# The last stage of a four-layer graph network: square root and normalisation on ScalarE, gathers alone on GpSimd, eight PSUM accumulators, longer lags

### Which function is being tuned?

```python
# x: (10000, 512), W_conv: (512, 128), W_lin: (128, 512), all float32
def _gcn_conv(x, edge_index, W_conv, b_conv):
    ...
    norm = deg_inv_sqrt[row] * deg_inv_sqrt[col]
    h = x @ W_conv
    msg = h[row] * norm[:, None]
    out = jax.ops.segment_sum(msg, col, num_segments=N)
    return out + b_conv
h = _gcn_conv(x, edge_index, W_conv, b_conv)
return h @ W_lin + b_lin
...
x = _layernorm(x + _L3_gnn_ref(x, edge_index, ...), axis=-1)   # (x - mean) / sqrt(var + 1e-5)
```

### What was edited?

ScalarE takes the square root (VectorE inverts it and multiplies the mean into an offset) and writes the normalised tile; the sum is written into the state in place of a buffer of four tiles; GpSimd keeps index copies, now one for four tiles, and the gathers; PSUM accumulators go from two and two to four and four; the buffers of the turned sums and of the output go from two to four; lags grow.

```diff
@@ -1623,17 +1623,21 @@
 
         with ExitStack() as s:
             ws = sb(s, "wls", [HID, D])
-            slotidx = sb(s, "n4_idx", [P, G // 2, FIELDS], I32)
+            slotidx = sb(s, "n4_idx", [P, 2, 2, FIELDS], I32)
             gA = sb(s, "n4_gA", [P, G, HID])
             gB = sb(s, "n4_gB", [P, G // 2, HID])
             hs = sb(s, "n4_hs", [P, G, HID])
             ohA = sb(s, "n4_ohA", [P, G, P])
             ohB = sb(s, "n4_ohB", [P, G // 2, P])
-            aT = sb(s, "n4_aT", [HID, 2, P])
-            xo = sb(s, "n4_xo", [P, 2, D])
-            ln = Norm(s, "n4", Q)
-            psA = [ps(s, f"n4_psA{i}") for i in range(2)]
-            psO = [ps(s, f"n4_psO{i}") for i in range(2)]
+            aT = sb(s, "n4_aT", [HID, Q, P])
+            xo = sb(s, "n4_xo", [P, Q, D])
+            st = sb(s, "n4_st", [P, G, 6])
+            mv = sb(s, "n4_mv", [P, G, 2])
+            sd = sb(s, "n4_sd", [P, G])
+            rs = sb(s, "n4_rs", [P, G])
+            nb = sb(s, "n4_nb", [P, G])
+            psA = [ps(s, f"n4_psA{i}") for i in range(4)]
+            psO = [ps(s, f"n4_psO{i}") for i in range(4)]
             w_ld = sem("n4_w")
             tp = TablePass(s, "t3", table3, sums3, HID, gA, ohA, psA[0])
             clear = sem("n4_clear")
@@ -1642,7 +1646,16 @@
             gA_ld = [sem(f"n4_gA{i}") for i in range(G)]
             gB_ld = [sem(f"n4_gB{i}") for i in range(G // 2)]
             hs_ld = [sem(f"n4_hs{i}") for i in range(G)]
-            o_st = [sem(f"n4_o_st{i}") for i in range(2)]
+            o_st = [sem(f"n4_o_st{i}") for i in range(Q)]
+            y_in = sem("n4_y_in")
+            st_in = sem("n4_st_in")
+            mv_in = sem("n4_mv_in")
+            sd_in = sem("n4_sd_in")
+            rs_in = sem("n4_rs_in")
+            nb_in = sem("n4_nb_in")
+            x_in = sem("n4_x_in")
+            seen = sem("n4_seen")
+            seen_act = sem("n4_seen_act")
             oh_in = sem("n4_oh_in")
             agg_done = sem("n4_agg_done")
             aT_in = sem("n4_aT_in")
@@ -1659,11 +1672,11 @@
                         sp.dma_start(hs[:, u, :], table3[rows(t), :]).then_inc(hs_ld[u], 16)
 
                     def store(t, u, r):
-                        wait(sp, ln.x_in, t + 1)
-                        sp.dma_start(out[rows(t), :], xo[:, u % 2, :]).then_inc(o_st[u % 2], 16)
-                    pipe(sp, [(load, 0), (store, 7)], NT, G)
-                    for i in range(2):
-                        sp.wait_ge(o_st[i], 16 * NT // 2)
+                        wait(sp, x_in, t + 1)
+                        sp.dma_start(out[rows(t), :], xo[:, u % Q, :]).then_inc(o_st[u % Q], 16)
+                    pipe(sp, [(load, 0), (store, 16)], NT, G)
+                    for i in range(Q):
+                        sp.wait_ge(o_st[i], 16 * NT // Q)
 
                 @block.gpsimd
                 def _(pool):
@@ -1674,42 +1687,37 @@
 
                     table_mode = pool.value_load(mode_i[0:1, 0:1], min_val=0, max_val=1)
 
-                    def fetch(into, table, field, v, signal):
+                    def fetch(into, table, c, k, field, signal):
                         pool.indirect_dma_start(
                             out=into, out_offset=None, in_=table,
-                            in_offset=bass.IndirectOffsetOnAxis(ap=slotidx[:, v, field:field + 1], axis=0),
+                            in_offset=bass.IndirectOffsetOnAxis(ap=slotidx[:, c, k, field:field + 1], axis=0),
                             bounds_check=NP - 1, oob_is_err=False).then_inc(signal, 16)
 
                     def indices(t, u, r):
-                        if u % 2:
+                        if u % Q:
                             return
-                        h = u // 2
-                        k = r * (G // 2) + h
-                        wait(pool, gA_ld[u], 16 * r)
-                        wait(pool, gA_ld[u + 1], 16 * r)
-                        wait(pool, gB_ld[h], 16 * r)
-                        nc.gpsimd.tensor_copy(slotidx[:, h, :], IDX[:, bass.ds(k, 1), :].rearrange("p a f -> p (a f)")
+                        for v in range(u, u + Q):
+                            wait(pool, gA_ld[v], 16 * r)
+                        wait(pool, gB_ld[u // 2], 16 * r)
+                        wait(pool, gB_ld[u // 2 + 1], 16 * r)
+                        nc.gpsimd.tensor_copy(slotidx[:, u // Q, :, :], IDX[:, bass.ds(r * (G // 2) + u // 2, 2), :]
                                               ).then_inc(idx_in, 1)
 
                     def gather(t, u, r):
                         if u % 2:
                             return
                         h = u // 2
-                        k = r * (G // 2) + h
                         wait(pool, agg_done, t + 2 - G)
-                        wait(pool, idx_in, k + 1)
+                        wait(pool, idx_in, r * (G // Q) + u // Q + 1)
                         pool.nop().then_inc(idx_seen, 1)
                         with pool.If(table_mode > 0):
-                            fetch(gA[:, u, :], sums3, EID_A, h, gA_ld[u])
-                            fetch(gA[:, u + 1, :], sums3, EID_A + 1, h, gA_ld[u + 1])
+                            fetch(gA[:, u, :], sums3, u // Q, h % 2, EID_A, gA_ld[u])
+                            fetch(gA[:, u + 1, :], sums3, u // Q, h % 2, EID_A + 1, gA_ld[u + 1])
                         with pool.Else():
-                            fetch(gA[:, u, :], table3, SRC_A, h, gA_ld[u])
-                            fetch(gA[:, u + 1, :], table3, SRC_A + 1, h, gA_ld[u + 1])
-                        fetch(gB[:, h, :], table3, SRC_B, h, gB_ld[h])
-
-                    def power(t, u, r):
-                        ln.power_of_two_tiles(pool, t, u % Q)
-                    pipe(pool, [(indices, 0), (gather, 2), (power, 8)], NT, G)
+                            fetch(gA[:, u, :], table3, u // Q, h % 2, SRC_A, gA_ld[u])
+                            fetch(gA[:, u + 1, :], table3, u // Q, h % 2, SRC_A + 1, gA_ld[u + 1])
+                        fetch(gB[:, h, :], table3, u // Q, h % 2, SRC_B, gB_ld[h])
+                    pipe(pool, [(indices, 0), (gather, 2)], NT, G)
 
                 @block.vector
                 def _(dve):
@@ -1728,28 +1736,57 @@
 
                     def sum_(t, u, r):
                         dve.wait_ge(O_done, t + 1)
-                        wait(dve, ln.x_in, t + 1 - Q)
-                        V.scalar_tensor_tensor(out=ln.y[:, u % Q, :], in0=psO[u % 2][:, :], scalar=dis3[:, bass.ds(t, 1)],
-                                               in1=state(t), op0=ALU.mult, op1=ALU.add).then_inc(ln.y_in, 1)
+                        V.scalar_tensor_tensor(out=state(t), in0=psO[u % 4][:, :], scalar=dis3[:, bass.ds(t, 1)],
+                                               in1=state(t), op0=ALU.mult, op1=ALU.add).then_inc(y_in, 1)
 
                     def statistics(t, u, r):
-                        ln.statistics(dve, t, u % Q)
+                        dve.wait_ge(y_in, t + 1)
+                        dve.nop().then_inc(seen, 1)
+                        V.bn_stats(st[:, u, :], state(t)).then_inc(st_in, 1)
 
                     def aggregate(t, u, r):
-                        ln.aggregate(dve, t, u % Q)
-
-                    def norm(t, u, r):
-                        wait(dve, o_st[u % 2], 16 * (r * (G // 2) + u // 2))
-                        ln.apply(dve, t, u % Q, xo[:, u % 2, :])
-                    pipe(dve, [(sum_, 3), (hots, 0), (statistics, 3), (norm, 5), (aggregate, 3)], NT, G)
+                        wait(dve, nb_in, t + 1 - G)
+                        dve.wait_ge(st_in, t + 1)
+                        dve.nop().then_inc(seen, 1)
+                        V.bn_aggr(mv[:, u, :], st[:, u, :]).then_inc(mv_in, 1)
+
+                    def invert(t, u, r):
+                        if u % 2:
+                            both = slice(u - 1, u + 1)
+                            dve.wait_ge(sd_in, t + 1)
+                            wait(dve, x_in, t + 1 - G)
+                            V.reciprocal(rs[:, both], sd[:, both]).then_inc(rs_in, 2)
+
+                    def offsets(t, u, r):
+                        if u % 2:
+                            both = slice(u - 1, u + 1)
+                            dve.wait_ge(rs_in, t + 1)
+                            V.scalar_tensor_tensor(out=nb[:, both], in0=mv[:, both, 0], scalar=-1.0, in1=rs[:, both],
+                                                   op0=ALU.mult, op1=ALU.mult).then_inc(nb_in, 2)
+                    pipe(dve, [(hots, 0), (sum_, 4), (invert, 8), (statistics, 4), (offsets, 8), (aggregate, 4)], NT, G)
 
                 @block.scalar
                 def _(act):
                     def turned(t, u, r):
                         act.wait_ge(agg_done, t + 1)
-                        wait(act, O_done, t - 1)
-                        nc.scalar.activation(aT[:, u % 2, :], psA[u % 2][:, 0:P], ACT.Copy).then_inc(aT_in, 1)
-                    pipe(act, [(turned, 0)], NT, G)
```

(28 more changed lines are left out.)

### What did one profiled run look like?

How to read it: one execution, slowest core, us unless ns; L and a number is a source line. 1 busy time by engine, 2 the same in 40 slices (tenths; PEclk the granted TensorE clock), 3 DMA queues, 4 the chain that set the end, 5 groups by cost and what they waited for, 6 DMA issues and landing times. The chain is left out here.

```text
span 1925.1 us, 32194 instructions
## 1 busy us (share of the span) xinstructions
PE 1629.1 (85%) x6701; PEld 1043.2 (54%) x6701; DVE 1477.7 (77%) x3146; ACT 771.2 (40%) x1492; POOL 1163.9 (60%) x1437
## 2 busy tenths in 40 slices
PE   4722799999999999939999978888887999968886
PEld 2311577777777767727877762222224777744443
DVE  8875677877777777469999945778786888847777
ACT  6911344444444444316666653333331333311000
POOL 4606566565656654146555537777763777767775
PEclk9855899999999999959999997999998999979889
DMA  1005344353534443136767634444541111134444
GB/s 40 0 6 154 100 141 151 117 157 110 163 113 147 140 125 110 39 131 215 227 221 217 220 133 126 144 146 144 144 127 50 49 50 49 44 97 141 143 142 139
DMA packets 152319, 236.44 MB, mean 123 GB/s; under 512 B 30371, under 2 KB 61715, under 8 KB 152272
## 3 DMA queue, kind: packets, MB, share of 16 engines
q1 hardware_dynamic: 119568, 169.01, 27.1%
q0 software_dynamic: 32704, 66.92, 13.1%
HBM read 203.24 MB, written 68.20 MB: 141 GB/s over the span
## 5 line engine op out<-in xcount | busy, mean ns | idle before, releaser
L1029 PE MATMUL psU<-w2p,gT 128*128 128x512 f32 x960 | 242.4, 402 | 18.1 <-DVE gT L882 17.9
L1019 PE MATMUL psG<-hT,w1p 128*128 128x512 f32 x960 | 245.1, 405 | 6.0 <-DVE hT L877 6.0
L1302 PE MATMUL n_psU<-wt_parts,n_xT 128*128 128x512 f32 x960 | 235.2, 394 | 0.0
L818 POOL TENSOR_TENSOR S<-S,sq 128x512 f32<-128x512 f32 x80 | 111.5, 1394 | 185.5 <-ACT sq L977 182.2
L1019 PEld LDWEIGHTS psG<-hT,w1p 128*128 128x128 f32 x960 | 177.8, 190 | 66.5 <-issue 26.6
L1029 PEld LDWEIGHTS psU<-w2p,gT 128*128 128x128 f32 x960 | 174.6, 188 | 66.7 <-DVE gT L882 22.8
L1302 PEld LDWEIGHTS n_psU<-wt_parts,n_xT 128*128 128x128 f32 x960 | 181.6, 189 | 38.4
L1072 DVE BATCH_NORM_STATS2 n_st<-n_y 128x6 f32<-128x512 f32 x240 | 165.0, 688 | 2.9
L1456 PE MATMUL n_psA<-n_gA,n_ohA 128*128 128x512 f32 x160 | 93.4, 667 | 47.4 <-ACT n_ohA L1439 26.5
L1182 POOL TENSOR_TENSOR X<-X,aB 128x512 f32 (+1 forms) x80 | 114.4, 1436 | 29.4 <-DMA X<-d_dram 28.9
L1429 ACT ACTIVATE n_y<-n_y,dis 128x512 f32<-128x512 f32 x80 | 57.7, 722 | 180.3 <-DVE n_y L1403 180.3
(11 more groups left out here) (317 smaller groups left out, 3995.9 us busy)
## 6 DMA issues: line engine op xcount, KB each, us to landing
xs<-in_x SPq DMA_DIRECT2D x80, 256.0 KB, 4.3
d_dram<-ds SPq DMA_DIRECT2D x80, 256.0 KB, 3.6
X<-d_dram SPq DMA_DIRECT2D x80, 256.0 KB, 3.5
n_x<-in_x SPq DMA_DIRECT2D x80, 256.0 KB, 2.9
table<-n_h SPq DMA_DIRECT2D x80, 256.0 KB, 3.1
n_y<-table SPq DMA_DIRECT2D x80, 256.0 KB, 2.7
out_x<-n_xo SPq DMA_DIRECT2D x80, 256.0 KB, 2.0
n_rid<-rid_dram SPq DMA_DIRECT2D x80, 64.0 KB, 2.9
```

The lines of the kernel that those rows point to most:

```text
L818: nc.gpsimd.tensor_tensor(S2[:], S2[:], sq[:, u, :], ALU.add).then_inc(s2_in, 1)
L1019: last_one = mm(psG[m % 2][:, :], w1p[:, i, c, f], hT[:, j, c, :], start=c + i + j == 0, stop=c + i == DC)
L1029: last_one = mm(psU[u % 2][:, :], gT[:, i, c, f], w2p[:, j, c, :], start=c + i + j == 0, stop=c + i == DC)
L1302: last_one = mm(psU[u % 2][:, :], xT[:, u % 2, i, f], wp[:, j, c, :], start=False, stop=c + i == DC)
```

### How fast was the old version?

| | |
|---|---|
| median of 3 runs | 1926.02 us (1924.03 to 1927.27) |
| the profiled execution's own time | 1926.89 us |
| its span in the profile | 1925.1 us |
| last stage, first to last gather issued | 1693.8 to 1907.3 us |
| 1740 to 1900 us: tiles passed | 58 in 160 us |
| of it 1780 to 1800 us: busy PE, DVE, ACT, POOL | 17.56, 15.29, 1.99, 15.40 us of 20; granted clock 0.83 |
| of it 1860 to 1880 us: busy PE, DVE, ACT, POOL | 15.68, 15.72, 1.94, 15.85 us of 20; granted clock 0.91 |
| ScalarE's copy of 128x128 (L1751) | 277 ns |
| ScalarE's scaled activation of 128x512, third stage (L1429) | 722 ns |
| VectorE's aggregate of the statistics (L1078) | 175 ns |

### What was predicted before the run?

It took a loop of waits between GpSimd and VectorE, 2.76 us a tile, as the bound; 80 x 0.43 us saved, some 34, gives 1926 - 34 = 1892, a better clock 1890 us, range 1877 to 1908.

### What happened to the run time?

Change in run time: -1.5%.

The kernel after took 1896.81 us (median of 4 executions, 1891.02 to 1897.22), the kernel before beside it 1925.03 us (1923.34 to 1927.27). The ratio is 0.9846, 95% interval 0.9824 to 0.9868: 1.5% faster. The profiled execution took 1896.64 us, its span is 1894.8 us.

The account below looks back on a forecast made before the run.

Parts of the forecast that it names:

- What bounds the kernel before: Last stage: nothing saturated for long; GpSimd and VectorE wait for each other, two tiles taking 5.52 us.
- GpSimd with gathers alone, 1.99 us a tile: Last stage: GpSimd with only gathers and index copies takes 3.98 us a pair, slightly less with half the copies.
- TensorE at full clock, 2.01 us: Last stage: TensorE at full clock goes from one tile to the next in 2.01 us.
- VectorE, 1.9 to 2.0 us: Last stage: VectorE's 2.17 us tile, without the apply's 0.54 us and with two small operations a pair, takes 1.9 to 2.0.
- 2.25 us a tile for exposed handoffs and stretches of lower clock: Last stage: three engines need about 2.0 us each; 2.25 us taken for exposed handoffs and granted clock below 1.
- 80 x 0.43 us, some 34 us: Last stage: from a mean of 2.68 us over 80 tiles, 0.43 us saved a tile, some 34 us.
- The further 2 us: Last stage: a somewhat better steady clock, as TensorE idles less, brings 1892 to 1890 us.
- The tail stays near its length: End of last stage: the tail of lags stays near 16 us; VectorE drains faster, ScalarE and a store come behind.
- The case made against a gain: In-order queues chain VectorE and ScalarE twice per pair, period stays 2.76 us, drain adds 5 us: 1931 us; slower 0.03.
- ScalarE has room: Last stage: ScalarE gets about 0.28 + 0.72 us plus a small root, far below 2 us; longer lags hide its round trip.
- the loop: Last stage before: gathers queue behind the root, root waits for VectorE's statistics, VectorE's apply for the root; 2.76 us.
- the clock: Last stage: stretches at a granted clock below 1, such as 0.83 from 1780 to 1800 us, help make 2.25 us.

Follow-up runs that it names:

- the five kernels at 2.38 us a tile and less: The kernel after, and it with normalisation back on VectorE, four accumulators, one-hots of eight tiles only, or VectorE staggered: ratios 0.9846, 0.9906, 0.9853, 0.9795, 0.9706.
- the three kernels bound by GpSimd: The kernel before, and the kernel after with the root back on GpSimd, or with root and normalisation both back: ratios 1, 0.9999, 1.0017.

### Why was the prediction right, and where it was off?

The main cause of the gain is that GpSimd no longer takes the reciprocal root. With the root alone put back on GpSimd, and all the rest of the change in place, the kernel took 0.9999 times the time of the kernel before (0.9983 to 1.0016), and the whole gain of 1.5% was gone. With the normalisation alone put back on VectorE the ratio was 0.9906, so that part is worth some 0.6%, and most of that only once GpSimd has been relieved: with the root on GpSimd, moving the normalisation shortened the stage by 2.7 us (236.8 to 234.1), with the root on ScalarE by 7.5 us (212.8 to 205.3). Halving the accumulators of the kernel after, with its first lags one shorter, left the ratio at 0.9853 against 0.9846, the same within the intervals.

Point by point:

- *What bounds the kernel before.* I said that nothing was saturated and that GpSimd and VectorE waited for each other in a loop. This step failed. GpSimd itself was the bound. Its timeline in the kernel before, one pair of tiles and the start of the pair ahead of it, and then the addition that begins the root, 1740 to 1860 us:

```profile
1749.67 1.09 POOL L1678 DMA_INDIRECT n_gA<-table,n_idx  x1 [0.96 <-POOL n_idx L1691]
...
1755.18 1.09 POOL L1678 DMA_INDIRECT n_gA<-table,n_idx  x1 [0.38 <-issue]
1756.58 1.02 POOL L1678 DMA_INDIRECT n_gA<-table,n_idx  x1 [0.31 <-issue]
1757.90 1.00 POOL L1678 DMA_INDIRECT n_gB<-table,n_idx  x1 [0.30 <-DVE n_mv L1078]
1758.92 0.20 POOL L1096 TENSOR_TENSOR n_ve<-n_mv,power_of 128x2 f32<-128x2 f32 x1
1759.27 0.72 POOL L1099 TENSOR_TENSOR n_rs<-n_ve,power_of 128x2 f32<-128x2 f32 x1
1759.97 0.18 POOL L1691 COPY n_idx<-IDX 128x6 int32 x1
1760.53 1.09 POOL L1678 DMA_INDIRECT n_gA<-table,n_idx  x1 [0.38 <-issue]
```

```profile
L1096 POOL TENSOR_TENSOR n_ve<-n_mv,power_of 128x2 f32<-128x2 f32 x22 | 4.5, 204 | 0.6
```

 That is 5.35 us for this pair, and three pairs in four take as much. The fourth takes 6.0 to 6.2, as the gap behind its index copy is 0.91 to 0.96 us in place of 0.38; it comes once in eight tiles, as often as GpSimd's loop turns, and the profile names no other engine for it (that the turn itself costs it is not shown). Eight tiles take 22.1 us (1749.67 to 1771.77), 2.76 a tile, which is the whole period of 1740 to 1900 us; the mean over all tiles is 2.71, as the first go faster. The gap of 0.30 us ahead of a pair's second and third gather belongs to the gather: the first of the stage, with nothing to wait for, have it as well (at 1695.14 us). The same gap is put down to VectorE once, but it is no longer than the others. Nor did the root wait for VectorE's statistics: in 120 us its addition had 0.6 us of idle time ahead of it. VectorE's idle time ahead of its normalisation was the consequence. That the rest of the change brought nothing (ratio 1.0017 with root and normalisation both put back) says the same: more slack would have helped a loop of waits, and can't help a full engine.
- *GpSimd with gathers alone, 1.99 us a tile.* Right: after the change it goes at this pace up to some 1755 us, and then idles behind the others (13.7 us busy of 20). With VectorE's statistics one tile later and its aggregate two, it kept 1.98 us a tile to the end.
- *TensorE at full clock, 2.01 us.* Right: once VectorE kept up, in that same run, TensorE was busy for 20.00 us of 20 at 1.99 us a tile. GpSimd was at its limit too, so the two are not told apart.
- *VectorE, 1.9 to 2.0 us.* This term was too small. VectorE needs 2.26 to 2.28 us and waits for nobody, because sum, statistics and aggregate of a tile follow one another and each waits for the end of the last. The 2.17 us that the term started from were read in the kernel before, where other work filled these gaps: one-hots between the sum (from 1799.48 us) and the statistics, the normalisation between the statistics and the aggregate.

```profile
1800.31 0.28 DVE L1726 TENSOR_SCALAR n_ohA<-iota,dlA 128x128 f32<-128x128 f32 x1
1800.51 0.69 DVE L1072 BATCH_NORM_STATS2 n_st<-n_y 128x6 f32<-128x512 f32 x1
...
1801.11 0.53 DVE L1104 TENSOR_SCALAR n_xo<-n_y,n_mv,n_rs 128x512 f32<-128x512 f32 x1
...
1801.56 0.18 DVE L1078 BATCH_NORM_AGGREGATE n_mv<-n_st 128x2 f32<-128x6 f32 x1
```

 The change moved the one-hots ahead of the sum and the normalisation to ScalarE, and so opened both gaps itself: after it, the statistics start 0.90 us after the sum and the aggregate 0.83 us after the statistics. Taking away the normalisation's 0.54 us could not give 0.54 us: put back alone, it cost 0.10 us a tile. With the same instructions staggered by a tile each, the distances were 0.67 and 0.60 us and the period fell to 1.99 us. The Trainium skill, "VectorE: DVE Perf Modes", section "The DRAIN you can't avoid", says that the semaphore costs nothing extra there, and that a next operation that isn't held starts earlier. The trace agrees with the second (an independent step started 0.67 us into one of 0.75); what costs here is not a semaphore's increment but the wait on the operation just ahead, 0.23 us each time.
- *2.25 us a tile for exposed handoffs and stretches of lower clock.* The sum was right (2.28 over 79 tiles), but its reason was not. The granted clock was 1.00 from 1710 to 1880 us, so it took no part in the steady state; the handoffs were not between engines but within VectorE. The surplus over 2.0 was VectorE's own, so the match of 2.25 with 2.28 is luck.
- *80 x 0.43 us, some 34 us.* Measured (2.71 - 2.28) x 79 = 34 us. The further 2 us that the forecast gave to a better clock have no counterpart: TensorE bounded neither kernel.
- *The tail stays near its length.* It grew instead, from 11.7 to 16.2 us behind the last tile's sums. (The forecast's 16 us ran from the last gather, which is no measure after the change, as GpSimd then runs ahead of the rest.) That is the mis-sized term: 4.5 us, which with the first gather 0.8 us earlier turns 34 into the 30 us between the two spans. The case made against a gain had named 5 us for the longer drain. The end of the kernel after shows it:

```profile
1886.51 0.69 DVE L1745 BATCH_NORM_STATS2 n_st<-X 128x6 f32<-128x512 f32 x1
...
1887.34 0.18 DVE L1751 BATCH_NORM_AGGREGATE n_mv<-n_st 128x2 f32<-128x6 f32 x1
...
1888.10 0.28 ACT L1780 ACTIVATE n_sd<-n_mv,power_of 128x2 f32<-128x2 f32 x1
1888.28 2.21 ACT L1787 ACTIVATE n_xo<-X,n_nb,n_rs 128x512 f32<-128x512 f32 x3
1888.46 0.17 DVE L1758 RECIPROCAL n_rs<-n_sd 128x2 f32<-128x2 f32 x1 [0.55 <-ACT n_sd L1780]
1888.73 0.16 DVE L1764 SCALAR_TENSOR_TENSOR n_nb<-n_mv,n_rs 128x2 f32<-128x2 f32 x1
1890.68 1.60 ACT L1787 ACTIVATE n_xo<-X,n_nb,n_rs 128x512 f32<-128x512 f32 x2 [0.19 <-DMA out_x<-n_xo]
```

 The last pair goes from VectorE to ScalarE, back, and back again. Five tiles of normalisation at 0.8 us stand at the end, and the last two wait 0.19 us for a store to free an output buffer.
- *ScalarE has room.* Right: about 10 us busy of 20, and its wait for VectorE is small (2.7 us in 120 ahead of the normalisation), though the normalisation took 0.81 us where the forecast took 0.72. The profile of the kernel after has no table load in the last stage; the last one is the square root's in the first stage (1283 ns), and copy and scaling run on behind it without another. The Trainium skill, "ScalarE: Activation LUTs", section "What ACT_TABLE_LOAD costs", puts a load at about 1283 ns and the whole switch to another set at about 2.66 us; the trace agrees with the first, and no run here shows the switch's full price.

That the time fell near the forecast's middle (1896.8 against 1890 us) is in part luck. The work moved off GpSimd was the right lever, but the sum rests on two readings that failed without harm (the loop and the clock), one term that was too small (VectorE's, hidden by an allowance for other things), and one that cost most of the difference (the tail).

### What carries over to other kernels?

An engine can be full at 75% busy: before calling it idle, add to its list the gaps that recur with its own instructions, and look whether any of its waits is longer than these. Small operations on the engine that bounds a stage are worth moving whatever their size in elements (two numbers in each of 128 rows held GpSimd for 1.04 us a pair here, and with the gaps that went with them a pair took 5.52 us in place of 3.97). On VectorE, let independent steps follow one another, and look at what an operation stood between before moving it away: a lag between a step and the one that needs it cost no instruction and brought some four fifths as much again as the whole change (the stage went from 234.8 to 205.3, and then to 181.0 us).

### What did the runs show of the hardware?

- GpSimd's gather of 128 rows is mostly busy for 1.00 to 1.09 us, and the next of the same pair starts 1.30 to 1.40 us after it; the power on 128x2 numbers took 0.72 us, the addition 0.20.
- ScalarE's normalisation with a scale and a bias for each partition took 0.81 us on 128x512, its scaled activation without such a bias 0.72.
- From 1740 to 1860 us TensorE's granted clock was 1.00 in every stretch of 20 us of the five kernels at 2.38 us a tile and less, where TensorE was busy for 17.35 to 20.00 us of the 20. In the three kernels bound by GpSimd it was busy for 15.5 to 18.2 us of 20, at a clock between 0.80 and 1.00.
